# Expert layer: computing only the chosen experts, on tokens sorted by expert into 39 tiles

**Profile.** The page is one execution under the profiler, slowest core; times in us unless marked ns, Lnnn a source line. Parts: engine busy times, 40 slices in busy tenths (PEclk is TensorE's granted clock), DMA queues, the critical chain, the costliest instruction groups (busy, mean ns, idle before and its releaser), DMA issues. The chain is left out here.

```text
span 1046.7 us, 22239 instructions
## 1 busy us (share of the span) xinstructions
PE 974.6 (93%) x7302; PEld 755.6 (72%) x7302; DVE 581.1 (56%) x1253; ACT 447.6 (43%) x1014; POOL 257.9 (25%) x396
## 2 busy tenths in 40 slices
PE   5576999999899999899999999999887999999998
PEld 2454777777677777677777777776656888888887
DVE  2656456556455556455655565662857455545445
ACT  2232554554455455345455455454342333333232
POOL 2021342342343333243343243010311101111010
PEclk9586999999899999899999999999978999999999
DMA  8000000000000000000000000000101001010002
GB/s 229 1 1 0 2 2 2 2 2 1 5 2 2 2 3 1 4 2 2 2 2 2 2 1 1 2 2 15 59 1 61 1 1 61 1 58 2 0 0 80
DMA packets 16345, 16.09 MB, mean 15 GB/s; under 512 B 5488, under 2 KB 12912, under 8 KB 16240
## 3 DMA queue, kind: packets, MB, share of 16 engines
q1 hardware_dynamic: 16240, 14.69, 4.6%
HBM read 12.59 MB, written 2.10 MB: 14 GB/s over the span
## 5 line engine op out<-in xcount | busy, mean ns | idle before, releaser
L764 DVE TENSOR_REDUCE pmax<-mxp 128x1 f32<-128x512 f32 (+3 forms) x384 | 200.4, 555 | 205.3 <-PE mxp L536 119.5
L672 ACT ACTIVATE prob<-sc 128x512 f32<-128x512 f32 (+3 forms) x384 | 186.0, 493 | 186.1 <-PE sc L564 101.8
L561 PE MATMUL sc<-qa,kst 114*128 114x512 f32 (+2 forms) x384 | 169.9, 442 | 9.0 <-issue 6.5
L535 PE MATMUL mxp<-kst,qa 112*128 112x512 f32 (+2 forms) x384 | 158.1, 412 | 7.7 <-DVE qb L758 3.4
L717 POOL TENSOR_TENSOR qa<-qa,nothing 48x512 fp32r<-48x512 f32 x64 | 66.3, 1036 | 349.7 <-ACT qa L658 339.5
L562 PE MATMUL sc<-qb,kst 112*128 112x512 f32 (+2 forms) x384 | 135.0, 351 | 0.0
L536 PE MATMUL mxp<-kst,qb 112*128 112x512 f32 (+2 forms) x384 | 133.8, 355 | 0.0
L575 PE MATMUL acc<-prob,vst 128*32 128x128 f32 x2304 | 110.0, 279 | 0.0
L1085 ACT ACTIVATE sg<-pc 128x512 f32<-128x512 f32 x64 | 38.1, 597 | 167.3 <-PE pc L72 167.3
L1163 DVE TENSOR_TENSOR hm<-sg,pc 128x512 f32<-128x512 f32 x64 | 43.9, 688 | 117.5 <-ACT sg L1085 117.5
L535 PEld LDWEIGHTS mxp<-kst,qa 112*128 112x128 f32 x384 | 75.2, 196 | 36.3 <-issue 15.1
(11 more groups left out here) (187 smaller groups left out, 1698.2 us busy)
## 6 DMA issues: line engine op xcount, KB each, us to landing
gu<-in_guT SPq DMA_DIRECT2D x8, 512.0 KB, 4.9
xT<-in_xT SPq DMA_DIRECT2D x4, 512.0 KB, 6.8
xin<-in_x SPq DMA_DIRECT2D x4, 512.0 KB, 9.6
dn<-in_dnT SPq DMA_DIRECT2D x8, 256.0 KB, 5.7
out_h<-h SPq DMA_DIRECT2D x4, 512.0 KB, 2.9
wkr<-in_W_krope SPq DMA_DIRECT2D x1, 512.0 KB, 5.8
wqx<-in_W_qrope SPq DMA_DIRECT2D x1, 256.0 KB, 6.1
wo<-in_W_o SPq DMA_DIRECT2D x1, 256.0 KB, 2.8
```

Source lines behind the costliest of these rows:

```text
L535: pe.matmul(out[:, 0:full], qa[0:ROWS, r, q], keys, start=True, stop=False)
L561: pe.matmul(out[:, left:W], kst[:, r, key], qa[:, r, q], start=True, stop=False)
L672: act.activation(prob[:, u, lo:W], sc[u % 2][:, lo:W], ACT.Exp, scale=SCALE).then_inc(exp_done, 1)
L764: dve.tensor_reduce(k["pmax"][:, ck, t:t + 1], mxp[x % 2][:, 0:w], AX.X, ALU.max).then_inc(max_taken, 1)
```

**Old kernel.**

- time, median of 3 runs: 1048.36 us
- the profiled execution, span: 1046.7 us
- its parts: preparation and attention to about 734 us, output projection and layer norms to about 764 us
- router product begins, its result is copied: 764.97 us, 768.67 us
- back-to-back products of the experts: about 801 to 1040 us
- last sums into h begin: 1042.50 us
- TensorE busy: 974.6 us (93%)
- VectorE, ScalarE, GpSimd busy: 581.1, 447.6, 257.9 us
- chain that ended last: share of the three lines of `three`: 8% each, 24% of the span

**Task.**

```python
h = tok(x)
h = h + attn(layernorm(h))
h = h + ffn(layernorm(h))

def ffn(x):                                # x: (2048, 256)
    probs = softmax(x @ gate_weight.T)     # (2048, 8)
    top_w, top_i = top_k(probs, 2)
    top_w = top_w / sum(top_w)
    # an expert that is no token's first choice is replaced by a similar one
    primary_mask[top_i[:, 0]] = True
    sim = where(primary_mask, similarity_matrix, -inf)
    best_j, best_sim = argmax(sim), max(sim)
    expert_map = where(~primary_mask & (best_sim >= 0.7), best_j, ids)
    rerouted = expert_map[top_i]
    combine[rows, rerouted] += top_w       # (2048, 8)
    g, u = split(einsum('nh,efh->enf', x, gate_up_proj))
    y = einsum('enf,ehf->enh', silu(g) * u, down_proj)
    return einsum('ne,enh->nh', combine, y)
```

**Change tried.** Two entries per token, 4,096 in all, are counted by chosen expert; each expert's entries are given slots that begin at a multiple of 128. With at most 127 empty slots for each expert 39 tiles of 128 slots hold them all. GpSimd scatters the normalised rows to `xs` in DRAM by 32 indirect transfers of 128 rows (1 KB a row), the queue of SyncE loads tile after tile, and TensorE turns the tile, multiplies it with the weights of the tile's expert (chosen by a register that it loads from `whose`), turns the hidden values and multiplies again. The results go to `ys` in DRAM; when all 39 tiles are stored, GpSimd gathers two rows per token by 32 indirect transfers, and VectorE adds them, weighted, to h. The tokens are now the stationary operand and the weights the moving one. The weights of all eight experts, in both parts, stay in SBUF. `xs` is filled with zeros during the attention stage. The rerouting of experts is applied to the owner of a tile and no longer to the tokens.

```diff
--- before.py
+++ after.py
@@ -40,6 +40,7 @@
 NW = B * T // W
 BIG = float(2 ** 100)
 LOWEST = -3.0e38
+NT = (2 * B * T + E * (P - 1)) // P
...
+            @block.sync
+            def _(sp):
+                sp.wait_ge(blank_ready, 1)
+                sp.dma_start(d["xs"].rearrange("(p n) e -> p n e", p=P), blank[:].to_broadcast([P, NT, D])).then_inc(xs_blank, 16)
+                sp.wait_ge(xs_blank, 16)
...
+        guh = sb("guh", [P, E, DC, 2 * F], F32R)
+        gul = sb("gul", [P, E, DC, 2 * F], F32R)
+        dnh = sb("dnh", [P, E, FC, D], F32R)
+        dnl = sb("dnl", [P, E, FC, D], F32R)
...
+        xs = sb("xs_sb", [P, 4, D])
+        xh = sb("xh", [P, 2, DC, P], F32R)
+        xl = sb("xl", [P, 2, DC, P], F32R)
+        sg = sb("sg", [P, 2, F])
+        hm = sb("hm", [P, 2, F])
+        hh = sb("hh", [P, 2, FC, P], F32R)
+        hl = sb("hl", [P, 2, FC, P], F32R)
+        ys = sb("ys_sb", [P, 4, D])
...
+                for e in range(E):
+                    u = e % 2
+                    if e >= 2:
+                        sp.wait_ge(w_split, e - 1)
+                    sp.dma_start(gu[:, u], d["guT"][e].rearrange("(c p) f -> p c f", p=P)).then_inc(w_in[u], 16)
...
+                def load(i):
+                    if i >= 4:
+                        sp.wait_ge(xt_ps, i - 3)
+                    sp.dma_start(xs[:, i % 4, :], d["xs"][i * P:(i + 1) * P, :]).then_inc(xs_in[i % 4], 16)
+
+                def store(i):
+                    sp.wait_ge(ys_ready, i + 1)
+                    sp.dma_start(d["ys"][i * P:(i + 1) * P, :], ys[:, i % 4, :]).then_inc(ys_out[i % 4], 16)
+
+                sp.wait_ge(scattered, 16 * 2 * TT)
+                for i in range(3):
+                    load(i)
+                for s in range(NT):
+                    if s + 3 < NT:
+                        load(s + 3)
+                    store(s)
...
+                for e in range(E):
                     pool.wait_ge(w_hi, e + 1)
...
+                    pool.tensor_tensor(gul[:, e], gu[:, e % 2], guh[:, e].bitcast(F32), ALU.subtract)
+                    pool.tensor_tensor(dnl[:, e], dn[:, e % 2], dnh[:, e].bitcast(F32), ALU.subtract).then_inc(w_split, 1)
+
+                pool.wait_ge(slots_ready, 1)
+                for t in range(TT):
+                    for c in range(2):
+                        pool.indirect_dma_start(d["xs"], bass.IndirectOffsetOnAxis(slot[:, c, t:t + 1], 0),
+                                                xn[:, t, :], None).then_inc(scattered, 16)
+
+                for r in range(4):
+                    pool.wait_ge(ys_out[r], 16 * len(range(r, NT, 4)))
+                for t in range(TT):
+                    for c in range(2):
+                        pool.indirect_dma_start(back[c][:, t, :], None, d["ys"],
+                                                bass.IndirectOffsetOnAxis(slot[:, c, t:t + 1], 0)).then_inc(back_in[t], 16)
...
+                pe.wait_ge(const2, 1)
+                pe.wait_ge(chosen, 1)
+                pe.matmul(ps[0][:, 0:P], lower[:], Q["m"][:].rearrange("p e t -> p (e t)"), start=True, stop=False)
+                pe.matmul(ps[0][:, 0:P], ones[:], Q["before"][:].rearrange("p e t -> p (e t)"), start=False, stop=True)
+                pe.matmul(ps[1][:, 0:E], ones[:], Q["in"][:, :, TT - 1], start=True, stop=True).then_inc(ranked, 1)
...
+                def turn_rows(i):
+
+                    pe.wait_ge(xs_in[i % 4], 16 * (i // 4 + 1))
+                    if i >= 2:
+                        pe.wait_ge(xl_ready, i - 1)
+                    for c in range(DC):
+                        last = pe.transpose(ps[i % 2][:, c * P:(c + 1) * P], xs[:, i % 4, c * P:(c + 1) * P], ident[:])
+                    last.then_inc(xt_ps, 1)
+
+                def up(i, e):
+
+                    pe.wait_ge(xl_ready, i + 1)
+                    if i >= 2:
+                        pe.wait_ge(hm_ready, i - 1)
+                    for c in range(DC):
+                        gh, gl = (w[:, bass.ds(e, 1), c, :].rearrange("p a f -> p (a f)") for w in (guh, gul))
+                        last = three(pe, ps[2 + i % 2][:], (xh[:, i % 2, c, :], xl[:, i % 2, c, :]), (gh, gl), c == 0, c == DC - 1)
+                    last.then_inc(g_ps, 1)
+
+                def turn_hidden(i):
+
+                    pe.wait_ge(hm_ready, i + 1)
+                    if i >= 2:
+                        pe.wait_ge(hl_ready, i - 1)
+                    for c in range(FC):
+                        last = pe.transpose(ps[4 + i % 2][:, c * P:(c + 1) * P], hm[:, i % 2, c * P:(c + 1) * P], ident[:])
+                    last.then_inc(ht_ps, 1)
+
+                def down(i, e):
+
+                    pe.wait_ge(hl_ready, i + 1)
+                    if i >= 2:
+                        pe.wait_ge(ys_ready, i - 1)
+                    for c in range(FC):
+                        wh, wl = (w[:, bass.ds(e, 1), c, :].rearrange("p a f -> p (a f)") for w in (dnh, dnl))
+                        last = three(pe, ps[6 + i % 2][:, 0:D], (hh[:, i % 2, c, :], hl[:, i % 2, c, :]), (wh, wl), c == 0, c == FC - 1)
+                    last.then_inc(d_ps, 1)
+
+                pe.wait_ge(w_split, E)
+                pe.wait_ge(whose_ready, 1)
+                owner = {}
+                turn_rows(0)
+                for s in range(NT + 2):
+                    if s < NT:
+                        owner[s] = pe.value_load(whose[0:1, s:s + 1], min_val=0, max_val=E - 1)
+                        up(s, owner[s])
+                    if s + 1 < NT:
+                        turn_rows(s + 1)
+                    if 1 <= s <= NT:
+                        turn_hidden(s - 1)
+                    if s >= 2:
+                        down(s - 2, owner[s - 2])
...
+                for e in range(4, E):
+                    high_weights(e)
...
+                def high_rows(i):
+                    act.wait_ge(xt_ps, i + 1)
+                    if i >= 2:
+                        act.wait_ge(g_ps, i - 1)
+                    act.activation(xh[:, i % 2], ps[i % 2][:, 0:D].rearrange("p (c n) -> p c n", n=P), ACT.Copy).then_inc(xh_ready, 1)
+
+                def silu(i):
+                    act.wait_ge(g_ps, i + 1)
+                    if i >= 2:
+                        act.wait_ge(hm_ready, i - 1)
+                    act.activation(sg[:, i % 2, :], ps[2 + i % 2][:, 0:F], ACT.Silu).then_inc(sg_ready, 1)
+
+                def high_hidden(i):
+                    act.wait_ge(ht_ps, i + 1)
+                    if i >= 2:
+                        act.wait_ge(d_ps, i - 1)
+                    act.activation(hh[:, i % 2], ps[4 + i % 2][:, 0:F].rearrange("p (c n) -> p c n", n=P), ACT.Copy).then_inc(hh_ready, 1)
+
+                def take(i):
+                    act.wait_ge(d_ps, i + 1)
+                    if i >= 4:
+                        act.wait_ge(ys_out[i % 4], 16 * (i // 4))
+                    act.activation(ys[:, i % 4, :], ps[6 + i % 2][:, 0:D], ACT.Copy).then_inc(ys_ready, 1)
+
+                high_rows(0)
+                for s in range(NT + 2):
+                    if s < NT:
+                        silu(s)
+                    if s + 1 < NT:
+                        high_rows(s + 1)
+                    if 1 <= s <= NT:
+                        high_hidden(s - 1)
+                    if s >= 2:
+                        take(s - 2)
...
+                did(dve.tensor_tensor(Q["m"][:], by_expert("f1"), by_expert("f2"), ALU.add))
+                did(dve.tensor_tensor_scan(Q["in"][:].rearrange("p e t -> p (e t)"), Q["fresh"][:].rearrange("p e t -> p (e t)"),
+                                           Q["m"][:].rearrange("p e t -> p (e t)"), 0.0, ALU.mult, ALU.add))
+                dve.tensor_tensor(Q["before"][:], Q["in"][:], Q["m"][:], ALU.subtract).then_inc(chosen, 1)
+
+                dve.wait_ge(ranked, 1)
+                did(dve.tensor_copy(V["some"][:], ps[1][:, 0:E]))
+                did(dve.tensor_tensor(full[:], V["some"][:].rearrange("p (e a) -> p e a", a=1).to_broadcast([P, E, TT]),
+                                      tens[:].rearrange("p (a t) -> p a t", a=1).to_broadcast([P, E, TT]), ALU.is_gt))
+                did(dve.tensor_reduce(V["tiles"][:], full[:], AX.X, ALU.add))
+                did(dve.tensor_tensor_scan(V["upto"][:], V["one"][:], V["tiles"][:], 0.0, ALU.mult, ALU.add))
+                did(dve.tensor_tensor(V["first"][:], V["upto"][:], V["tiles"][:], ALU.subtract))
+                did(dve.scalar_tensor_tensor(out=Q["pos"][:], in0=V["first"][:].rearrange("p (e a) -> p e a", a=1).to_broadcast([P, E, TT]),
+                                             scalar=float(P), in1=ps[0][:, 0:P].rearrange("p (e t) -> p e t", e=E), op0=ALU.mult, op1=ALU.add))
+                did(dve.tensor_tensor(Q["s1"][:], by_expert("f1"), Q["pos"][:], ALU.mult))
+                did(dve.tensor_tensor(Q["s2"][:], by_expert("f2"), Q["pos"][:], ALU.mult))
```

(246 more changed lines are left out.)

85 lines of the change are left out of this document (18 added, 67 removed).

**Outcome.** Slower: a run takes 2.3% more time than it did.

The changed kernel took 1071.76 us (median of 4 runs, 1069.15 to 1076.06) against 1048.81 us of the kernel before in the same comparison: a ratio of 1.0231, 95% interval 1.0203 to 1.0259. It is slower by 23 us. The profiled execution took 1074.3 us, against 1046.7 us of the one before; it is the slowest of the four, whose spans are 1067.4 to 1074.3 us.

A forecast was written before the change was run, and what follows sets the result against it. The prediction took TensorE as the bound before the change and latency after it: 790 us to the scatter, 39 scatter, 180 tiles, 39 gather, 12 store, sum and output make 1060 us against 1046.7 us; range 990 to 1130 us.

The forecast's parts named there:

- the mechanism: Whole kernel behind the router: TensorE's saved work turns into latency, a slight loss; chance of slower 0.56.
- the tiles: Tile stretch: a period of 4.4 us for 41 steps, 180 us.
- the scatter: Before the first tile: 32 indirect transfers of 128 KB, estimated at 39 us, starting near 790 us.
- The saving of TensorE's work: Expert products: about 267 us of TensorE's work become 103 us, so about 160 us go.
- the loop: Each tile: landing 2.1 us, transposes and down product 1.3 us, copy about 0.36 us, hand-overs 0.5 us: 4.3 us.
- the load of tile s+4: SyncE's queue in the tile loop: said to be issued only behind the store of tile s+1.
- The 5.5 us: Tile period at the half clock of 770 us, where products cost 0.33 us: nearer 5.5 us.
- 39 us each way: Scatters and gathers, 32 each: 67 us one after another, 34 us two in flight, estimated at 39 us.
- store, sum and output: End of the kernel: about 12 us, with the first load included.
- Slots: Routing, which the products now wait for: slots expected near 782 us.
- GpSimd's weight splits: Before the scatter: eight splits of 2.4 us and 1.3 us, with staging loads between, hold its start to near 790 us.
- The other side: Scatters and gathers of 34 us, tile at 3.6 us through early loads, ending near 1015 us; chance of faster 0.40.

**Why the prediction was right in kind and too small.**

The forecast was 1060 us, a loss of about 1%, with a range of 990 to 1130 us. Measured were 1071.76 us and a loss of 2.3%. The time lies in the range and on the side forecast, and the mechanism is the one that was named; the loss is nearly twice as large. What failed is the size of a term: the tiles, put at 180 us, took 191.7 us, because loads that land late were put at nothing; the scatter, put at 39 us, took 44.3 us.

**Main cause.** The saving of TensorE's work was real, but it turned into waiting. In the 304 us behind the router TensorE is without work for 171 us: 61 us in the tile stretch, 91 us during scatter and gather, the rest during the routing. The part in the tiles was avoidable: SyncE's queue issues the load of a tile only behind the store of an earlier one, so that every tile waits for a round trip through DRAM. With each load issued one store earlier and nothing else changed, the kernel took 1013.8 us instead of 1071.8 us, and 3.3% less than the kernel before (ratio 0.9671, interval 0.9639 to 0.9704). The 39 tiles then took 130.9 us instead of 191.7 us. These 61 us alone are more than the whole loss. Halving the scatters and gathers, which leaves out every token's second choice, turned the loss too: 1020.7 us in one run. With only two of six gate and up products in each tile the kernel did not get faster, 1085.9 us in one run, in which the clock of the tile stretch fell from 0.91 to 0.62.

**The tile's period.** The prediction set up the loop as load 2.1 us, turns and down products 1.3 us, copy 0.36 us, hand-overs 0.5 us, and took 4.4 us. An undisturbed period in the trace is 4.32 us, of load 2.08 us, turns 0.66 us, down products 0.76 us, copy 0.39 us, issue of the store 0.32 us and small gaps, so the loop was sized rightly. (One detail was misread and changes nothing in the sum: the load of tile s+4 stands right behind the store of tile s, not s+1; the fifth load was issued at 852.52 us, behind the first store at 852.16 us.) The step that was too small is the sum over the tiles: 180 us, and about 4 of the 12 us for the first load (2.0 us) and the last store (1.7 us), against 191.7 us. Seven of 39 loads took 3.4 to 4.1 us in the profiled execution, 11 us more together than at 2.1 us, which the sum had put at nothing; beside each of them a 16 KB packet of the profile's instruction queue was on its way, and no load without one took over 2.5 us. With half of the scatters and gathers no load took over 2.5 us, and the same 39 tiles took 181.7 us. With the load issued one store earlier seven loads were late too, by up to 1.5 us, but the loads stood outside the loop, and the loads next to them followed one another every 3.0 to 3.2 us as elsewhere.

The 5.5 us that the prediction gave for a tile at the lower clock is borne out by the kernel with two of six gate and up products: two loads while its clock was low, at 896.88 and 902.39 us, are 5.51 us apart.

**Scatter and gather.** The estimate was 39 us each way from a 128 KB load that lands in 2.1 us, between one and two in flight. 32 scatters took 44.3 us up to the first tile's load: 1.27 us each, one gap of 2.28 us, and 2.4 us for the last to land, which the sum had left out. This is the other undersized term, by 5 us. The gathers follow at 1.26 us each; with the last landing, sums and output they took 46.3 us where 39 us and some 8 of the 12 us for store, sum and output were put down. That they stand on the path in full is shown: with half of the transfers both stretches were shorter by 41 us together. The Trainium skill, "DMA: Bandwidth & Descriptors", section "Anatomy of one DMA — SWDGE (gpsimd) path", gives about 2.0 us plus the bytes at 436 GB/s for one transfer from GpSimd; an estimate by it is 2.3 us for 128 KB. The trace agrees for the time to landing of a scatter, 2.4 us; a gather took 2.8 us. What the path pays for each transfer of the row is the 1.27 us from one to the next.

**Routing.** Slots were expected near 782 us and the scatter near 790 us, held back by GpSimd's weight splits. The scatter began at 792.0 us, but the slots were last, at 791.7 us, and the splits had ended at 790.2 us. So the 790 us held in part by luck: the splits ended when they were expected to, but the slots, expected 8 us ahead of them, came 1.5 us behind them. VectorE's routing was slower than its rows of before, because the split of the last four experts now runs beside it. Places in the timeline of the changed kernel (start, length, engine, what):

```profile
773.29 0.29 DVE L1242 TENSOR_TENSOR r_eq<-r_p,s_m 128x128 f32<-128x128 f32 x1
...
773.54 2.35 POOL L973 TENSOR_TENSOR gul<-gu,guh 128x1024 fp32r<-128x1024 f32 x1 [11.79 <-ACT dnh L1114]
773.62 2.42 DVE L1243 TENSOR_TENSOR r_cd<-r_eq,iot 128x128 f32<-128x128 f32 x1
...
775.85 1.31 POOL L974 TENSOR_TENSOR dnl<-dn,dnh 128x512 fp32r<-128x512 f32 x1
776.07 0.29 DVE L1244 TENSOR_REDUCE s_c<-r_cd 128x16 f32<-128x128 f32 x1
...
786.63 2.34 POOL L973 TENSOR_TENSOR gul<-gu,guh 128x1024 fp32r<-128x1024 f32 x1
786.65 2.34 DVE L1263 TENSOR_TENSOR v_first<-v_upto,v_tiles 128x8 f32<-128x8 f32 x1
```

An operation that takes 0.29 us at 780.95 us, with no split beside it, took 2.42 us and ended with GpSimd's, and one on 8 columns took 2.34 us. The reduction at 776.07 us, beside the next split, was not held. The Trainium skill, "SBUF — State Buffer", section "Who interferes with whom", says that a VectorE instruction with two inputs in SBUF contends with a GpSimd instruction that reads SBUF, for an exclusive lock, while a reduction never does; the trace agrees. On the path this cost at most the 1.5 us between the end of the splits and the slots, since the scatter could not have begun before 790.2 us.

**The other side.** The strongest way to a faster kernel was said to be scatters of 34 us and a tile at 3.6 us, near 1015 us, if loads land early enough. The changed kernel did not do that; with the load one store earlier a tile took 2.9 us and the kernel 1013.8 us, although scatter and gather stayed as slow as they were (42.5 us up to the first load, 46.6 us from the first gather to the end). That its time is the one named is a coincidence of the two.

**The sum** was 790 + 39 + 180 + 39 + 12 = 1060 us; the profiled execution has 792.0 + 44.3 + 191.7 + 46.3 = 1074.3 us, where the 12 us of loads, stores, sums and output are inside the last two. The four executions of the new kernel lie between 1067.4 and 1074.3 us, so some of the 14 us between the sums is this execution's own.

**What to carry to other kernels.**

Leaving work out pays only if what takes its place does not run in a chain: count the work that is left on each engine (here 2.8 us of TensorE's a tile at the full clock: six products of 0.23 us, six of 0.12 us, turns of 0.66 us) and beside it the longest loop through a queue (here 4.3 us), and believe the longer. In a queue that works in order a store that waits for a result holds up every load behind it, so loads should be issued ahead of the stores that could delay them; here that one line was worth 58 us. Loads outside the loop can also land late without harm. Sorting through DRAM costs two passes that nothing overlaps here, the scatter before the first product and the gather after the last: at 128 rows a transfer and 1.27 us each they were, with the last sums and the output, some 90 us.

**What was not expected of the hardware.**

Taking work from TensorE made the kernel slower, in one run. With four of twelve products of each tile left out, the granted clock of the tile stretch was 0.62 instead of 0.91, TensorE alternating between work and a wait for the load in both. A down product advanced by 0.21 us instead of 0.12 us, as it does at the lower of the two levels, and a tile took 4.81 us instead of 4.56 us. With the load out of the loop the clock was 1.00 over the middle of the tiles.

A load of 128 KB that usually lands in 2.1 us took 2.8 to 4.1 us in 16 cases of four kernels, each time beside a 16 KB packet of the profile's instruction queue. In a loop that waits for every load, 39 tiles with seven such loads took 191.7 us and 39 tiles with none 181.7 us; that the packet is the cause was not tested by itself.
